# Order of small filler units, of context transposes and masks, and SBUF homes of reloaded tiles in a transformer block on eight cores

**Trace summary.** How to read it: one execution, slowest core, us unless ns; L and a number is a source line. 1 busy time by engine, 2 the same in 40 slices (tenths; PEclk the granted TensorE clock), 3 DMA queues, 4 the chain that set the end, 5 groups by cost and what they waited for, 6 DMA issues and landing times.

```text
span 1066.4 us, 17124 instructions; the slowest of 8 cores (1058.2 to 1066.4 us)
## 1 busy us (share of the span) xinstructions
PE 1012.4 (95%) x6278; PEld 455.0 (43%) x6278; DVE 550.4 (52%) x1013; ACT 549.0 (51%) x838; POOL 187.5 (18%) x185
## 2 busy tenths in 40 slices
PE   3999999999999999898999899999999999999998
PEld 1444444454444444333444344444444444444443
DVE  6568979654645546455469870012120433734523
ACT  2335254267878888676895454333333353341321
POOL 2021423400000002110022227850000000023030
PEclk9999999999999999998999999999999999999999
DMA  9983377642111018460076999950300025041211
GB/s 171 211 215 74 85 149 158 132 88 71 32 25 26 19 25 131 72 90 9 9 210 193 135 154 157 211 101 6 79 1 2 1 40 119 1 119 79 41 79 79
DMA packets 94688, 95.90 MB, mean 90 GB/s; under 512 B 67856, under 2 KB 75152, under 8 KB 93328
## 3 DMA queue, kind: packets, MB, share of 16 engines
q0 software_dynamic: 20112, 52.74, 26.6%
q1 hardware_dynamic: 74496, 42.07, 16.5%
HBM read 91.94 MB, written 16.78 MB: 102 GB/s over the span
## 4 chain that ended last, share of the span: by engine, by line
PE 72%; DVE 17%; issue 4%; SPq 2%; DMA 2%; ACT 2%; DVEq 0%; ACTq 0%
PE ub L908 11%; PE db L1449 10%; PE db L1415 10%; PE db L355 7%; PE sd L1063 7%; PE db L381 6%; PE db L369 5%; PE ct L1108 5%; PE ub L918 4%; DVE st L420 3%; PE db L1428 3%; PE db L1402 2%; DVE XRa L478 1%; SPq L599 1%; PE db L1387 1%
## 5 line engine op out<-in xcount | busy, mean ns | idle before, releaser
L1076 ACT ACTIVATE AT<-sd 128x512 bf16<-128x512 f32 (+3 forms) x384 | 170.4, 513 | 9.9 <-PE sd L1063 9.6
L1082 ACT ACTIVATE AT<-sd 128x1024 bf16<-128x1024 f32 (+1 forms) x128 | 124.3, 971 | 58.8 <-PE sd L1063 57.2
L1498 ACT ACTIVATE HM<-db,csts 128x512 bf16<-128x512 f32 x128 | 80.9, 684 | 138.8 <-PE db L1415 138.8
L1449 PE MATMUL db<-HM,f2U 128*128 128x512 bf16 x512 | 120.3, 379 | 1.3 <-ACT HM L1498 1.3
L1415 PE MATMUL db<-P,f1V 128*128 128x512 bf16 x512 | 120.3, 379 | 1.0 <-ACT P L1486 1.0
L1108 PE MATMUL ct<-AT,VA 128*64 128x512 bf16 (+3 forms) x640 | 87.3, 351 | 8.8 <-DVE ctt L1119 5.0
L1063 PE MATMUL sd<-Qr,Kr 64*128 64x512 bf16 (+3 forms) x640 | 89.2, 353 | 0.3
L1449 PEld LDWEIGHTS db<-HM,f2U 128*128 128x128 bf16 x512 | 49.9, 98 | 62.1 <-issue 2.9
L1415 PEld LDWEIGHTS db<-P,f1V 128*128 128x128 bf16 x512 | 50.0, 98 | 61.7 <-issue 1.7
L1592 DVE CAST P<-db 128x1024 bf16<-128x1024 f32 x4 | 4.9, 1225 | 137.9 <-PE db L1449 137.9
L908 PE MATMUL ub<-x1T,Wq 128*64 128x512 bf16 x512 | 69.8, 388 | 5.3 <-DVE Kr L988 1.8
(11 more groups left out here) (162 smaller groups left out, 1390.1 us busy)
## 6 DMA issues: line engine op xcount, KB each, us to landing
S<-xs POOLq DMA_DIRECT2D x32, 512.0 KB, 13.3
xs<-X SPq DMA_DIRECT2D x4, 2048.0 KB, 9.0
x_out<-S SPq DMA_DIRECT2D x15, 512.0 KB, 2.6
wr<-wrT POOLq DMA_DIRECT2D x4, 1024.0 KB, 17.4
X<-x_in SPq DMA_DIRECT2D x2, 2048.0 KB, 14.3
f1V<-fc1V POOLq DMA_DIRECT2D x16, 256.0 KB, 4.9
f2U<-fc2U POOLq DMA_DIRECT2D x32, 128.0 KB, 5.3
CN<-cs SPq DMA_DIRECT2D x112, 24.0 KB
```

What stands on the lines that cost most here:

```text
L1076: m = act.activation(AT[q % 4][:, TB * s + off:TB * (s + 1)], SD[:, b0 + off:b0 + TB], AF.Exp, scale=0.125).then_inc(a_exp, 1)
L1082: act.activation(c3(AT[q % 4])[:, :, off:TB], SD[:, b0:b0 + 2 * TB].rearrange("p (s t) -> p s t", t=TB)[:, :, off:TB], AF.Exp, scale=0.125 ...
L1449: m = pe.matmul(DB[2 + p2 // 2][:, TB * (p2 % 2):TB * (p2 % 2 + 1)], f2U[ic // 8][:, 512 * (ic % 8) + 128 * p2:512 * (ic % 8) + 128 * (p2 ...
L1498: m = act.activation(HM[i % 4][:, TB * e:TB * (e + 1)], DB[job_db[("H", b, i)]][:, TB * e:TB * (e + 1)], AF.Gelu_apprx_tanh, bias=scol("fc ...
```

**Old kernel.**

| what | before |
|---|---|
| time of the runs, median (lowest to highest) | 1068.68 us (1066.74 to 1068.92) |
| time of the profiled execution | 1068.18 us |
| its span on the slowest core (core 0) | 1066.4 us |
| spans of the eight cores | 1058.2 to 1066.4 us |
| mean granted TensorE clock of the cores | 0.990 (core 0) to 0.998 (core 1) |
| TensorE busy on core 0 | 1012.4 us (95%) |
| VectorE, ScalarE, GpSimd busy | 550.4, 549.0, 187.5 us |

**Computes.**

```python
# x: (8, 2048, 1024); 16 heads of 64; low ranks 48 (q, k, v), 768 (out), 512 (mlp)
x = x + 0.5 * ffn(layernorm(x))            # r = sigmoid(xr @ W_r.T); k = relu(xk @ W_k.T)**2
                                           # ffn = r * (k @ W_v.T); xr, xk mix a row and the one before
h = x + block(layernorm(x)):
    y = layernorm(x, ln1)
    Q = y @ q_U @ q_V + q_b;  K = y @ k_U @ k_V + k_b;  V = y @ v_U @ v_V + v_b
    ctx = softmax(causal(Q @ K.T / 8)) @ V
    h = x + ctx @ out_U @ out_V + out_b
    x2 = layernorm(h, ln2)
    block = h + gelu(x2 @ fc1_U @ fc1_V + fc1_b) @ fc2_U @ fc2_V + fc2_b
x = x + 0.5 * ffn(layernorm(x))
```

**Change tried.**

- Fillers of one matmul group ("short": Wq, A, ob, bo, fb) are taken out of the queue of the long ones; at most one goes into a step, after the step's long ones. Their release and due steps move (Wq of a pair some four steps earlier), and the ratios that size the fillers go from 1.3 and 1.2 to 1.31 and 1.225.
- The bank of a unit is assigned by which bank is free, with a long unit that is open over several steps holding its own; numbers go by the order in which the units end.
- In a step VectorE does `dve_inv` (transpose of the context, reciprocal) ahead of the masks, not behind them. `dve_hs` runs four steps earlier.
- Tiles 8 to 14 of x get homes that are free sooner, so that 15 reloads, not 8, are issued in the steps of the last pair. Half of fc1_V (quarters 2 and 3) moves to places that are free later and is loaded behind three and four quarters of fc2_U. `x2T`, `HM` and weights of the last ffn move along; `wv3` is split in two loads.

```diff
     S = [at("S%d" % t, D, F32, kb) for t, kb in enumerate(
-        (64, 68, 88, 92, 96, 84, 136, 140, 100, 144, 148, 72, 76, 80, 32, 36))]
-    x2T = [at("x2T%d" % i, CH * TB, BF16, (120, 152)[i]) for i in range(2)]
+        (64, 68, 88, 92, 96, 84, 136, 140, 12, 16, 20, 24, 28, 120, 124, 100))]
+    x2T = [at("x2T%d" % i, CH * TB, BF16, (72, 152)[i]) for i in range(2)]
-    f1V = [at("f1V%d" % q, 4 * 1024, BF16, (176, 184, 16, 24)[q]) for q in range(4)]
+    f1V = [at("f1V%d" % q, 4 * 1024, BF16, (176, 184, 144, 32)[q]) for q in range(4)]
-    HM = [at("HM%d" % i, 1024, BF16, 8 + 2 * i) for i in range(4)]
+    HM = [at("HM%d" % i, 1024, BF16, (8, 10, 80, 82)[i]) for i in range(4)]
...
     def fill(jobs, first, last, ratio):
-        jobs, left, cur, i = list(jobs), 0.0, None, 0
+        long, short = ([x for x in jobs if (matmuls(x[2]) == 1) == k] for k in (False, True))
+        left, cur, i = 0.0, None, 0
         for g in range(first, last + 1):
             left += room(g, ratio(g))
+            tail = min([x for x in short if x[0] <= g], key=lambda x: x[1], default=None)
+            if tail and left < cost(tail[2]) and g < tail[1]:
+                tail = None
+            if tail:
+                left -= cost(tail[2])
             while left > 0:
...
+            if tail:
+                assert g <= tail[1], (tail, g)
+                short.remove(tail)
+                slots[g].append((tail[2], 0, 1))
...
     def pair_jobs(p):
         due = [step_of(p, j, 0) - 2 for j in range(NB)]
-        jobs = [(STEPS * (p - 1) - 2, STEPS * (p - 1) + 1 if p > 1 else due[0], ("Wq", p, h))
+        jobs = [(max(11, STEPS * (p - 1) - 6) + 2 * h, max(14, STEPS * (p - 1) - 1), ("Wq", p, h))
                 for h in range(2)]
         for kind in "QK":
-            jobs += [(STEPS * (p - 1), due[j], (kind, p, j)) for j in range(NB)]
+            jobs += [(STEPS * (p - 1) + (14 if p == 1 else 0), due[j], (kind, p, j)) for j in range(NB)]
...
-        jobs.append((g, g + 4, u))
-    fill(jobs, 11, STEPS * 7 - 1, lambda g: 1.3 if g < STEPS * 4 else 1.2)
+        jobs.append((g, g + 6, u))
+    fill(jobs, 11, STEPS * 7 - 1, lambda g: 1.31 if g < STEPS * 4 else 1.225)
...
+    for u, first, last in starts:
+        if first:
+            if opened is not None:
+                k = 1 - unit_bank[opened]
+            else:
+                k = min(range(2), key=lambda k: unit_no.get(on_bank[k], -1))
+            unit_bank[u], unit_prev[u] = k, on_bank[k]
...
-        bank, kind = UB[g % 2], u[0]
+        bank, kind = UB[unit_bank[u]], u[0]
         if i0 == 0:
-            if g >= 2:
-                pe.wait_ge(u_ev, g - 1)
+            if unit_prev[u]:
+                pe.wait_ge(u_ev, done(*unit_prev[u]))
...
+            dve_ends(dve, g)
             dve_mask(dve, p, j, 2 * n)
             dve_mask(dve, p, j, 2 * n + 1)
-            dve_tails(dve, g)
-            if g >= STEPS * NP - 8:
-                dve_hs(dve, g - (STEPS * NP - 8))
+            dve_norms(dve, g)
+            if HS <= g < HS + 8:
+                dve_hs(dve, g - HS)
...
-        for t in range(8):
+        for t in range(NT - 1):
             pool_at(pool, 7, 2 + 2 * t)
             pool_reload(pool, t)
-        for i in range(4):
-            pool_at(pool, 7, 18 + 2 * i)
-            pool_f1v(pool, 2, i)
...
     def pool_phase2(pool):
-        for t in range(8, NT):
-            if t < 14:
-                pool_at(pool, 7, 26 + 2 * (t - 8))
-            pool_reload(pool, t)
-
+        pool_reload(pool, NT - 1)
+        pool.wait_ge(a_qk, 320)
+        for q in range(3):
+            pool_f2u(pool, q)
+        for i in range(4):
+            pool_f1v(pool, 2, i)
+        pool_f2u(pool, 3)
         for i in range(4):
             pool_f1v(pool, 3, i)
-        for q in range(4):
-            pool_f2u(pool, q)
```

More of the change, by code:

```diff
@@ L261, in build_program @@
     S = [at("S%d" % t, D, F32, kb) for t, kb in enumerate(
-        (64, 68, 88, 92, 96, 84, 136, 140, 100, 144, 148, 72, 76, 80, 32, 36))]
-    x2T = [at("x2T%d" % i, CH * TB, BF16, (120, 152)[i]) for i in range(2)]
+        (64, 68, 88, 92, 96, 84, 136, 140, 12, 16, 20, 24, 28, 120, 124, 100))]
+    x2T = [at("x2T%d" % i, CH * TB, BF16, (72, 152)[i]) for i in range(2)]
     P1 = [at("P1%d" % b, 4 * TB, BF16, 104 + 4 * b) for b in range(NB)]
     f1U = at("f1U", CH * 512, BF16, 128)
-    f1V = [at("f1V%d" % q, 4 * 1024, BF16, (176, 184, 16, 24)[q]) for q in range(4)]
+    f1V = [at("f1V%d" % q, 4 * 1024, BF16, (176, 184, 144, 32)[q]) for q in range(4)]
     f2U = [at("f2U%d" % q, CH * 512, BF16, (40, 48, 56, 160)[q]) for q in range(4)]
     f2V = at("f2V", 4 * D, BF16, 0)
-    HM = [at("HM%d" % i, 1024, BF16, 8 + 2 * i) for i in range(4)]
+    HM = [at("HM%d" % i, 1024, BF16, (8, 10, 80, 82)[i]) for i in range(4)]
     P2 = at("P2", 4 * TB, BF16, 168)
     zu = [at("zu%d" % i, D, BF16, (192, 194, 172, 174)[i]) for i in range(4)]
-    wk3 = [at("wk3%d" % i, 4 * D, BF16, (120, 152)[i]) for i in range(2)]
+    wk3 = [at("wk3%d" % i, 4 * D, BF16, (72, 152)[i]) for i in range(2)]
     wr3 = [at("wr3%d" % i, 4 * D, BF16, (128, 104)[i]) for i in range(2)]
-    wv3 = at("wv3", CH * D, BF16, 16)
+    wv3 = [at("wv3%d" % i, 4 * D, BF16, (144, 32)[i]) for i in range(2)]
     f3.zT = [at("zTb%d" % i, CH * TB, BF16, (176, 160)[i]) for i in range(2)]
@@ L281, in build_program @@
     f3.rt = [at("rtb%d" % i, 1024, BF16, 116 + 2 * i) for i in range(2)]
-    f3.tt = [at("ttb%d" % i, 1024, F32, 8 + 4 * i) for i in range(2)]
+    f3.tt = [at("ttb%d" % i, 1024, F32, (8, 80)[i]) for i in range(2)]
     f0.x = lambda t: X[:, D * t:D * (t + 1)]
@@ L291, in build_program @@
     f3.wr = lambda c: wr3[c // 4][:, D * (c % 4):D * (c % 4 + 1)]
-    f3.wv = lambda c: wv3[:, D * c:D * (c + 1)]
+    f3.wv = lambda c: wv3[c // 4][:, D * (c % 4):D * (c % 4 + 1)]
     with ExitStack() as ps:
@@ L796, in fill @@
     def fill(jobs, first, last, ratio):
-        jobs, left, cur, i = list(jobs), 0.0, None, 0
+        long, short = ([x for x in jobs if (matmuls(x[2]) == 1) == k] for k in (False, True))
+        left, cur, i = 0.0, None, 0
         for g in range(first, last + 1):
             left += room(g, ratio(g))
+            tail = min([x for x in short if x[0] <= g], key=lambda x: x[1], default=None)
[3 more added lines that the diff above has]
+                left -= cost(tail[2])
             while left > 0:
                 if cur is None:
-                    ready = [x for x in jobs if x[0] <= g]
+                    ready = [x for x in long if x[0] <= g]
                     if not ready:
@@ L807, in fill @@
                     x = min(ready, key=lambda x: x[1])
-                    jobs.remove(x)
+                    long.remove(x)
                     cur, due, i = x[2], x[1], 0
@@ L816, in fill @@
                     cur = None
-        assert not jobs and cur is None, (jobs, cur)
+            if tail:
+                assert g <= tail[1], (tail, g)
+                short.remove(tail)
+                slots[g].append((tail[2], 0, 1))
+        assert not long and not short and cur is None, (long, short, cur)
     def pair_jobs(p):
         due = [step_of(p, j, 0) - 2 for j in range(NB)]
-        jobs = [(STEPS * (p - 1) - 2, STEPS * (p - 1) + 1 if p > 1 else due[0], ("Wq", p, h))
+        jobs = [(max(11, STEPS * (p - 1) - 6) + 2 * h, max(14, STEPS * (p - 1) - 1), ("Wq", p, h))
                 for h in range(2)]
         for kind in "QK":
-            jobs += [(STEPS * (p - 1), due[j], (kind, p, j)) for j in range(NB)]
+            jobs += [(STEPS * (p - 1) + (14 if p == 1 else 0), due[j], (kind, p, j)) for j in range(NB)]
         return jobs
@@ L837, in build_program @@
         g = since[u[0]] + (2 * i if u[0] == "A" else 5 * u[1] if u[0] == "bo" else 0)
-        jobs.append((g, g + 4, u))
-    fill(jobs, 11, STEPS * 7 - 1, lambda g: 1.3 if g < STEPS * 4 else 1.2)
+        jobs.append((g, g + 6, u))
+    fill(jobs, 11, STEPS * 7 - 1, lambda g: 1.31 if g < STEPS * 4 else 1.225)
     fill([(STEPS * 7, STEPS * 8 - 2, ("W", hc, h)) for hc in range(6) for h in range(2)],
          STEPS * 7, STEPS * 8 - 2, lambda g: 1.12)
[L842 to L846, removed]
+    unit_no, unit_bank, unit_prev = {}, {}, {}
+    starts = [(u, True, True) for u in early + prelude] + [
+        (u, i == 0, n == matmuls(u)) for s in slots for u, i, n in s]
+    on_bank, opened = [None, None], None
+    for u, first, last in starts:
[5 more added lines that the diff above has]
+            unit_bank[u], unit_prev[u] = k, on_bank[k]
+            on_bank[k] = u
+            if not last:
+                opened = u
+        if last:
+            unit_no[u] = len(unit_no)
+            if opened == u:
+                opened = None
+    NU = len(unit_no)
     u_pe, u_ev = sem("u_pe"), sem("u_ev")
@@ L1165, in build_program @@
     INV, NORM = 1, 2
+    HS = STEPS * 7 + 8
     def steps():
@@ L1192, in act_phase1, with dve_ends @@
             act_exp(act, p, j, 2 * n + 1)
```

(21 more changed lines are left out.)

**Outcome.** Run time stayed within half a per cent, down by 0.32%.

The changed kernel took 1065.59 us (median of ten runs, most of them within 1064.9 to 1066.2), the kernel before in the same session 1069.04 us. The ratio is 0.9968 with a 95% interval of 0.9957 to 0.998: faster by 0.3%, 3.4 us, where 9 us were forecast.

What follows compares the result with a forecast made beforehand. TensorE was taken to bound the kernel through the attention and the boundary behind it, by its waits and clock losses. Terms 3 + 3 + 3 + 1 = 10 us, taken as 9 us: 1059.7 us, range 1052 to 1066 us.

Steps and rivals of the forecast that it cites:

- Short units last: Attention fillers: of 5.6 us that long units wait for evictions of their banks, about 3 us go.
- the `pe_av` matmuls hide the eviction of a short unit at the end of a step: Attention: short units at a step's end have pe_av matmuls behind them covering their eviction; basis for about 3 us.
- Transposes ahead of masks: Borders between pairs in the attention: of 5.0 us waiting for the transposed context, about 3 us come back.
- 3.7 us for masks should hardly move: Attention, 230 to 640 us: TensorE's 3.7 us of waits for masks stay nearly the same.
- The boundary: Behind the attention: reloads and fc1_V no longer beside transposing DMAs, dve_hs out of the way earlier; about 3 us.
- The clock: Stretch at 490 us, losing 2.6 us: fewer idle moments save perhaps 1 us of clock drops on the slowest core.
- fc1_V later costs nothing: Mlp: quarters 2 and 3 of fc1_V arrive later, but their products stand eight and twelve jobs in; no cost.

Runs made afterwards that it cites:

- memory part alone: Kernel before with plain copies, plus only the new homes, 15 reloads in the last pair's steps and half of fc1_V behind fc2_U: ratio 0.9967, median 1066.26 us.
- base of copies: Kernel before with its transposing DMAs of the normalized tiles turned into plain copies to the same places, nothing else changed: 1067.92 us, ratio 0.9997.

**Why the prediction was right or wrong.**

The forecast was 1059.7 us, made of four terms: 3 us from transposes ahead of the masks, 3 us from short units last in their steps, 3 us at the boundary behind the attention, and 1 us of clock drops. The direction was right. The size was not: 3.4 us came instead of 9.

In what follows, "with copies" marks kernels in which plain copies took the place of the transposing DMAs; the kernel before took 1067.92 us so, 0.9997 of its own time.

**The main cause of the outcome.** The kernel got faster at the boundary, where the tiles of x are reloaded earlier, and it got no faster in the attention (355.1 us on the median core before and after), because one filler unit undid what was gained there. It is `fb`, which prepares the mlp's bias and makes VectorE scale f1U for 2.2 us. With this unit put back in its old step, and copies, the changed kernel took 1060.53 us; with it in the new step 1063.81 us. The attention took 351.05 us with the unit put back.

**Short units last: the step that failed is that the `pe_av` matmuls hide the eviction of a short unit at the end of a step.** For `fb` they did not. The rule for short units also puts them off, and `fb`, the dearest, went to the last step it may have, where its eviction and the 2.2 us of scalings behind it stand ahead of a context transpose on VectorE. TensorE waited 2.35 us for that transpose and ran at half clock afterwards: 3.3 us by the times above, for which the forecast had no term. What should have been done is to work `fill` through for the one unit whose eviction takes much longer than the 0.7 us of the others. The Trainium skill, in "DVE: scalar operands, raw-bit mode, write accounting and state across instructions", section 5 ("Flops that outlive an instruction"), says that VectorE's queue is one in-order queue. The trace agrees: a transpose whose input was complete at 513.8 us began at 515.70 us, when the scalings were done.

For the other units the forecast 3 us were there as waits and not as time. TensorE's waits for a free filler bank fell from 9.3 to 6.2 us. But the long units' waits (6.8 us) went to none while the short ones' rose from 2.5 to 6.2 us: a short unit behind a long one needs a free bank too. On cores without a clock drop the times from one filler matmul to the next add up to 156.4 us in the kernel before and 156.4 us in the changed one with `fb` put back. The term was worth nothing at full clock. Where the 3.1 us of recorded waits went inside these 156.4 us was not found.

**Transposes ahead of masks: a second step failed, "3.7 us for masks should hardly move".** I took the 5.0 us of waits for transposed contexts as recoverable by 3 us. With the order changed alone they all went, and the waits for masks rose from 3.9 to 8.2 us: at a border between pairs the first matmul with the new context needs the transpose and the mask, and VectorE does both in a row. The attention fell by 0.9 us on cores without a clock drop (352.4 to 351.5 us), where 3 us were forecast. In the whole change the mask waits are 5.7 us, 2 us more than before.

**The boundary: the size was about right on the slowest cores, and part of it was given back.** On the slowest core the two stages behind the attention took 67.7 us before and 64.2 us after, 3.5 us less, where 3 us were forecast; on the median core 67.0 and 63.8 us. DMA traffic from 565 to 600 us, core 0, before:

```profile
DMA packets 8053, 7.20 MB, mean 206 GB/s; under 512 B 6013, under 2 KB 6516, under 8 KB 8052
...
S<-xs POOLq DMA_DIRECT2D x8, 512.0 KB, 8.9
f1V<-fc1V POOLq DMA_DIRECT2D x4, 256.0 KB, 15.0
...
x2T<-zu SPq DMA_TRANSPOSE x7, 7.5
```

and in the changed kernel:

```profile
DMA packets 6157, 2.49 MB, mean 71 GB/s; under 512 B 5403, under 2 KB 6028, under 8 KB 6156
...
S<-xs POOLq DMA_DIRECT2D x1, 512.0 KB, 3.6
x2T<-zu SPq DMA_TRANSPOSE x7, 3.1
```

Eight reloads and a quarter of fc1_V stood in this stretch and do so no more, and a transposed tile lands 3.1 us after its issue (median), where it took 7.5 us before. The memory part alone, with copies, brought the wait for x2T to 1.1 to 1.3 us on every core (1.1 to 4.0 us before), but on five cores a clock drop stayed behind the last masks, so that the median core won only 0.5 us (66.6 to 66.1 us). The forecast also had `dve_hs` out of the way as a part of it. Moved by itself that brought nothing (ratio 1.001): the output projection ran at full clock, but TensorE then waited 2.4 to 4.9 us for x2T, with a clock drop behind that wait on seven cores. The two parts pay together: with the whole change and copies it was 63.5 us. What was given back is 1.1 us of the mlp stage (250.6 to 251.7 us). The change also splits the eviction of the last product with f1U, so that the first product with f1V needn't wait for it (1.0 us of waiting before, 0.2 us now); the first product with f2U then waits 0.7 us for the GELU. The stage before that moment is 1.1 us shorter and the one behind it 1.1 us longer: a wait moved, not removed.

**The clock: the term was too small, and it is what came nearest to the missing gain.** From the first score to the first product with f1V, half clock cost the median core 5.1 us of full speed before (the slowest 6.8 us), 3.4 us in the changed kernel, and nothing on seven of eight cores with `fb` put back. So 1.7 us came back where 1 us was forecast, and the new wait kept the rest. Whether a core drops is not settled by its waits alone: before, cores with 18.5 us of waits in the attention had two drops or none.

With the unit in its old place 1060.53 us were measured with copies, 0.8 us from the forecast. That this is near the sum is luck. By the medians of the stages it is 5.9 us less than the kernel before with copies: 1.4 us in the attention at full clock, where transposes and short units were to give 6; about 2.6 us of clock drops in the attention, where 1 us was forecast; 3.1 us at the boundary, less 1.1 us given back in the mlp. The rest of the 7.4 us by the times lies in the slowest cores, which had the most drops and the longest wait for x2T. The filler ratios, the choice of banks and the moved Wq units were not tested one by one.

**fc1_V later costs nothing**, as forecast: TensorE has no wait for the loads of f1V in the changed kernel.

**What to carry to other kernels.**

When an engine does two things in a row and a third instruction needs both, the wait is booked on the one that ends last; swapping them renames the wait. Take from a wait only what is left when its next condition is met, and check a gain in waits against the time from matmul to matmul: here 5.1 us of waits were worth 1.4 us. When a scheduler gets freedom to put work off, look up where the one odd unit lands: the mean unit tells nothing of it. And where a wait of 1 to 5 us stands in front of a busy TensorE stage, count a clock drop behind it as a likely second cost, of 1.7 us or twice that here, and expect it to follow the wait to wherever that is moved.

**What the runs showed of the hardware.**

- A clock drop of TensorE cost 1.7 us of full speed or a multiple of it: 96 matmuls of 128x512 took 20.88 us at full clock and 22.57 us with a drop at their start, 32 of them 7.07 us and 8.75 to 9.68 us. The same waits brought it on some cores and not on others: waits of 0.46 and 1.03 us, 1.6 us apart, ahead of the output projection brought one on five of the eight cores with the memory part alone and on six in the base of copies; the waits of the attention (18.0 to 19.0 us) brought two drops on five cores before and none on three.
- Plain copies of a 128x1024 bf16 tile within SBUF took the place of transposing ones at no gain. Beside the reloads a transposed tile landed 6.2 to 8.2 us after its issue and a copied one 6.0 to 8.4 us (medians of each core, 540 to 600 us); without them it was 3.1 to 3.7 us and 3.0 to 4.3 us. What crowded them was other traffic, not the transposing.
- TensorE's recorded waits are not its lost time: 18.5 and 13.4 us of waits stood in stretches of 352.4 and 351.0 us with the same matmuls at full clock.
